# Node groups six steps behind the messages, with their transposes and one-hot rows at other places of the step

**Trace summary.** The page is one execution under the profiler, slowest core; times in us unless marked ns, Lnnn a source line. Parts: engine busy times, 40 slices in busy tenths (PEclk is TensorE's granted clock), DMA queues, the critical chain, the costliest instruction groups (busy, mean ns, idle before and its releaser), DMA issues.

```text
span 1065.8 us, 23780 instructions
## 1 busy us (share of the span) xinstructions
PE 1020.0 (96%) x4903; PEld 574.1 (54%) x4903; DVE 958.3 (90%) x4368; ACT 887.2 (83%) x3251; POOL 731.8 (69%) x1282
## 2 busy tenths in 40 slices
PE   4899999999999999999999999999999999999976
PEld 2345555555555555555555555555555555555555
DVE  6999999999999999999999999999999999999972
ACT  6888888888888888888888888888888888888852
POOL 6887767676777777677777777677776767777320
PEclk9999999999999999999999999999999999999987
DMA  4445555556565564555555554655656556555562
GB/s 108 107 126 148 143 148 159 147 137 161 148 160 145 138 172 137 146 159 147 149 153 152 152 151 137 162 148 142 161 139 160 148 145 159 145 144 142 137 163 73
DMA packets 177888, 154.47 MB, mean 145 GB/s; under 512 B 17574, under 2 KB 150878, under 8 KB 177742
## 3 DMA queue, kind: packets, MB, share of 16 engines
q1 hardware_dynamic: 155885, 100.88, 33.6%
q0 software_dynamic: 20384, 51.32, 20.6%
q10 hardware_dynamic: 1472, 0.74, 0.3%
HBM read 101.31 MB, written 51.56 MB: 143 GB/s over the span
## 4 chain that ended last, share of the span: by engine, by line
PE 55%; ACT 29%; issue 9%; DVE 3%; POOL 3%; DMA 1%; ACTq 0%; POOLq 0%; DVEq 0%
PE y_ps L739 17%; PE y_ps L743 15%; PE win_ps L757 9%; PE win_ps L754 8%; ACT z L591 8%; ACT hw L625 7%; ACT h L609 6%; ACT h L602 6%; PE hT_ps L749 6%; ACT z L587 2%; POOL xg L543 2%; DVE sum_a L952 1%; DMA xg<-x,idx 1%; POOL u L490 1%; DVE sum_b L952 1%
## 5 line engine op out<-in xcount | busy, mean ns | idle before, releaser
L543 POOL DMA_INDIRECT xg<-x,idx x392 | 400.1, 1021 | 74.0 <-issue 34.6
L739 PE MATMUL y_ps<-w_all,hT 128*128 128x512 f32 x784 | 412.6, 608 | 4.3 <-DVE sum_a L952 4.0
L743 PE MATMUL y_ps<-w_all,hT 128*128 128x512 f32 x784 | 400.4, 592 | 0.0
L490 POOL TENSOR_TENSOR u<-z 128x128 f32<-128x128 f32 x392 | 182.3, 465 | 190.6 <-ACT z L591 186.6
L591 ACT ACTIVATE z<-y_ps,mix 128x128 f32<-128x128 f32 x784 | 245.2, 368 | 45.7 <-PE y_ps L743 45.4
L952 DVE SCALAR_TENSOR_TENSOR sum_b<-y_ps,mix,sum_b 128x128 f32<-128x128 f32 x784 | 267.0, 341 | 0.0
L743 PEld LDWEIGHTS y_ps<-w_all,hT 128*128 128x128 f32 x784 | 149.3, 190 | 187.9 <-issue 163.1
L587 ACT ACTIVATE z<-y_ps,mix 128x128 f32<-128x128 f32 x392 | 141.1, 360 | 96.2 <-PE y_ps L739 94.8
L952 DVE SCALAR_TENSOR_TENSOR sum_b<-y_ps,mix,z 128x128 f32<-128x128 f32 x392 | 134.7, 344 | 69.5 <-ACT z L587 68.7
L625 ACT ACTIVATE hw<-xw,shift,nrstd 128x128 f32<-128x128 f32 x391 | 191.3, 493 | 0.0
L739 PEld LDWEIGHTS y_ps<-w_all,hT 128*128 128x128 f32 x784 | 125.5, 190 | 78.5 <-issue 52.5
(11 more groups left out here) (99 smaller groups left out, 1156.7 us busy)
## 6 DMA issues: line engine op xcount, KB each, us to landing
seg<-msgs SPq DMA_DIRECT2D x391, 104.8 KB
msgs<-msg SPq DMA_DIRECT2D x98, 258.0 KB, 2.7
xw<-x POOLq DMA_DIRECT2D x97, 256.0 KB, 3.2
out<-res SPq DMA_DIRECT2D x97, 256.0 KB, 3.9
type_bc<-type_rows SPq DMA_DIRECT2D x56, 112.0 KB, 3.8
xg<-x,idx POOLq DMA_INDIRECT x392, 3.1
w_all<-weight ACTq DMA_DIRECT2D x1, 512.0 KB, 8.2
dst_i<-dst ACTq DMA_DIRECT2D x1, 196.0 KB, 2.5
```

Of the source, the lines that this page charges most:

```text
L490: nc.gpsimd.tensor_tensor(u[:, r, :], z[:, r, 0, :], z[:, r, 1, :], ALU.add).then_inc(s_u, 1)
L543: nc.gpsimd.indirect_dma_start(xg[:, q, j, :], None, x, bass.IndirectOffsetOnAxis(ap=idx[:, q, j:j + 1], axis=0)).then_inc(s_gather[q * G ...
L739: nc.tensor.matmul(y_ps[2 * t % 5][:, :, :], hT[:, q, j, :], w_all[:, B // 2:B, :], start=True, stop=True).then_inc(s_y_high, 1)
L743: nc.tensor.matmul(y_ps[(2 * t + 1) % 5][:, :, :], hT[:, q, j, :], w_all[:, 0:B // 2, :], start=True, stop=True).then_inc(s_y, 1)
```

**Old kernel.**

| | before |
|---|---|
| time, median of 3 (lowest to highest) | 1063.93 us (1062.38 to 1064.87) |
| profiled execution, its own time | 1067.6 us |
| its span | 1065.8 us |
| TensorE matmul busy | 1020.0 us, 96% |
| VectorE busy | 958.3 us, 90% |
| ScalarE busy | 887.2 us, 83% |
| GpSimd busy | 731.8 us, 69% |
| mean granted TensorE clock | 0.99 of full |

**Computes.**

```python
def reference(x, src, dst, etype, norm, weight, w_comp, loop_weight, h_bias):   # N = E = 50000, D = F = 128
    h = maximum(layernorm(x), 0)                      # 32 relations, 8 bases
    W_rel = einsum('rb,bdf->rdf', w_comp, weight)
    agg = segment_sum(h[src] * norm, etype * N + dst) # (relation, node, 128)
    out = einsum('rnd,rdf->nf', agg, W_rel) + h_bias + h @ loop_weight
    return x + relu(out)
```

**Modification.** The node groups run six steps behind the messages instead of nine, and a window needs two stored edge groups instead of three. On the sync engine the segment load stands in front of the message store of the iteration. On TensorE the window transposes stand behind the second pair of products instead of the first, directly in front of the window sums of the group one before; ScalarE's copy of them moves behind the second half of the edge ReLUs. On VectorE the one-hot rows stand in front of the results, in the middle of the step, instead of at its end.

```diff
--- before.py
+++ after.py
@@ -39,16 +39,16 @@
 HRING = 2
 HALF = P // 2
 SEG_P = 104
-AHEAD = 3
-X_AT = 4
-SEG_AT = 4
-REL_AT = 8
-STATS_AT = 5
-STD_AT = 6
-RELU_AT = 7
-TURN_AT = 8
-SUMS_AT = 9
-OUT_AT = 8
+AHEAD = 2
+X_AT = 2
+SEG_AT = 2
+REL_AT = 6
+STATS_AT = 2
+STD_AT = 3
+RELU_AT = 4
+TURN_AT = 5
+SUMS_AT = 6
+OUT_AT = 5
 MODE_STORE = 40
 SPAN = 8
 CROWD_STEP = 18
@@ -425,13 +425,13 @@
                     sp.dma_start(out[(NW - 1) * P:N, :], res[0:LAST, r, LAST_FULL, :]).then_inc(n_out[r], 16)
 
             for g in range(NGW + OUT_AT):
+                if node_group(g, SEG_AT) is not None:
+                    load_windows(g - SEG_AT)
                 if g < NG:
                     store_messages(g, g // RING, g % RING)
                 if g == MODE_STORE:
                     sp.wait_ge(s_mode, 1)
                     sp.dma_start(mode, mode_i[:, :]).then_inc(s_table, 16)
-                if node_group(g, SEG_AT) is not None:
-                    load_windows(g - SEG_AT)
                 if node_group(g, OUT_AT) is not None:
                     store_results(g - OUT_AT)
 
@@ -665,12 +665,12 @@
                                          scale=1.0 / D).then_inc(s_std, 1)
                 if node_group(g, STD_AT) is not None:
                     window_std(g - STD_AT)
-                if node_group(g, TURN_AT) is not None:
-                    window_hT(g - TURN_AT)
                 window(0)
                 mixing(1)
                 if here:
                     normalised(range(G // 2, G))
+                if node_group(g, TURN_AT) is not None:
+                    window_hT(g - TURN_AT)
                 window(1)
                 mixing(2)
                 if here:
@@ -777,9 +777,9 @@
                         products(g - 1, (q - 1) % RING, j)
 
                 messages(0)
+                messages(1)
                 if node_group(g, TURN_AT) is not None:
                     window_transposes(g - TURN_AT)
-                messages(1)
                 if node_group(g, SUMS_AT) is not None:
                     window_sums(g - SUMS_AT)
                 messages(2)
@@ -1096,6 +1096,8 @@
                     nc.vector.reciprocal(rstd[:, q, :], std[:, q, :]).then_inc(s_rstd, 1)
                 if more:
                     means(g + 1, (q + 1) % RING)
+                if node_group(g, TURN_AT) is not None:
+                    window_rows(g - TURN_AT)
                 if node_group(g, SUMS_AT) is not None:
                     window_results(g - SUMS_AT)
                 tile_slot(g, n, q, 2, False)
@@ -1119,8 +1121,6 @@
                     window_shift(g - STD_AT)
                 if node_group(g, STATS_AT) is not None:
                     window_means(g - STATS_AT)
-                if node_group(g, TURN_AT) is not None:
-                    window_rows(g - TURN_AT)
                 if 0 < g <= ROW_STEPS:
                     row_step(g - 1)
                 if g == CROWD_STEP + 1:
```

**Forecast.** TensorE was taken to bound the steady part, though only nearly. From 1064 us, steady steps -24, tail -20 and head +8 gave 1028 us, between 1012 and 1048 us.

**Effect.** Run time went down by 4.1%.

| | before | after |
|---|---|---|
| time, median | 1064.4 us | 1020.9 us (1019.5 to 1024.3) |
| ratio, 95% interval | | 0.9588 (0.9563 to 0.9614) |
| profiled span | 1065.8 us | 1020.1 us |
| start of step 9 | 95.4 us | 102.1 us |
| steps 9 to 97 | 915.2 us, 10.40 a step | 883.3 us, 10.03 a step |

The last three rows are read from the start of ScalarE's copy of the edge transposes (L680), which stands once in every step with edge work; "behind that" is from its last start to the end of the span. By them the head grew by 6.8 us, the steady steps shrank by 31.9 and the tail by 20.6 (taken before rounding): together the 45.7 us of the two spans.

What follows compares the result with a forecast made beforehand.

Steps and rivals of the forecast that it cites:

- TensorE's own step is 10.04 us, and the wait of the transposes vanishes when they stand behind the second pair: Steady steps: TensorE alone needs 10.04 us of 10.35; transposes about 1.7 us later no longer wait for ScalarE's last node ReLU.
- The steady gain is 0.27 us a step, 24 us in all: Steady steps: of the 0.31 us difference in step length, 0.27 us saved over some 90 steps, -24 us.
- The one-hot rows fill VectorE's regular idle time of 0.74 us a step: VectorE, steady steps: rows of about 0.6 us mostly fill the 0.74 us idle before a sum that waits for ScalarE.
- Head, 8 us more: Before the steady part: three more groups of node work, some 3 us each, enter a busy VectorE, +8 us.
- Tail, 20 us less, by five groups left instead of eight: After VectorE's last messages: five groups remain instead of eight, only two loads follow the last store, 20 us less.
- No new wait from the shorter lag: Slots, rings and message store to segment load: whole microseconds stay spare in every step, so no new wait.
- The way to a slower kernel: VectorE's rows and results delay the third sum slot 0.6 us; step 10.6 us, time near 1076 us; slower given 0.05.

**Why the prediction was right, and where its terms were off.**

The kernel became faster by 43.5 us (1064.4 to 1020.9 us, ratio 0.9588, 0.9563 to 0.9614); 1028 us was forecast, with a range of 1012 to 1048 us that held the time.

**The main cause** is the place of the window transposes, with ScalarE's copy of them; the steady steps give 31.9 us of the 45.7 us between the two profiled spans. Before, the transposes stood behind the first pair of products, where they waited for a node ReLU that ScalarE does last in its step, behind work that itself waits for TensorE. This ring, 5.2 us over ScalarE and 5.2 us over TensorE, kept TensorE standing for about 0.3 us a step, and a step took 10.40 us. Behind the second pair the ReLU has been done for 1.5 us: the step is 10.03 us and TensorE is busy 400.00 us of 400. With them put back in the changed kernel, the step was 10.40 us again and the kernel took 1054.8 us; moved alone in the kernel before, they gave the step of 10.03 us and 1035.3 us (ratio 0.973, 0.9682 to 0.9778). In all eight combinations of the three parts the step follows this part alone.

Step by step:

- *TensorE's own step is 10.04 us, and the wait of the transposes vanishes when they stand behind the second pair.* Right: 10.03 us, and the wait fell from 83.3 us in 86 steps to one of 1.9 us.
- *The steady gain is 0.27 us a step, 24 us in all.* The mechanism was right and the size too small. The gap between the two step lengths had been read as 0.31 us, from a count of matmul records, and then discounted to 0.27. The step of before is 10.40 us by the starts of one instruction per step, so the gap is 0.37 us, and it came in full: 31.9 us. The count misled because its stretch ends in the middle of a step. A step has 50 records, but 24 of them, the window sums, run in 2 us of it; the same 400 us begun 1 to 10 us later hold 1915 to 1937 records, which would be steps of 10.33 to 10.44 us. The recurring start of one instruction is the better clock.
- *The one-hot rows fill VectorE's regular idle time of 0.74 us a step.* This failed as an argument for the steady part. VectorE's work is the same wherever the rows stand. In the kernel before, the rows moved alone left that wait at 60.6 us in all (63.4 before) and the step at 10.40 us. In the changed kernel it fell to 0.40 us a step (35.2 us in 87); with the rows put back alone it was 0.59 us (52.1 in 88), and the step still 10.03 us. So the rows take about half of what the wait lost, and the step does not depend on it.
- *Head, 8 us more.* Right in sign and nearly in size: 6.8 us, since three more groups of node work enter steps that had been 8 to 10 us long.
- *Tail, 20 us less, by five groups left instead of eight.* The number came out (20.6 us) by luck, since it priced the groups by a tail that was slow for two further reasons. Before, a group's rows stood behind the results of the group before, which waited for its sums, and the next sums waited for the rows; and TensorE's granted clock was at half for part of that tail. Each group then took 5.0 us; with the rows in front and the clock at 1.00 it took 3.4 us, and the tail was 11.8 us shorter with the lag left at nine. By the estimate from the sums' durations a little over half of that is the clock. The lag alone, whose tail also kept the full clock, takes 20.1 us off the tail, and both together 20.6: the gains overlap. Where the rows are in front already, five groups instead of eight are worth only about 8 us (43.5 to 35.7 us, and 42.8 to 34.7 us with the transposes moved too).
- *No new wait from the shorter lag.* Right for the steady steps. In the tail one shows: with six steps of lag the loads of the last two groups wait for the last message store, and GpSimd stood 9.46 us for the first of them, where its longest such wait was 5.79 us before. The next to last sums then came 4.6 us behind the ones before them instead of 3.3 us.
- *The way to a slower kernel: rows and results hold back the next products, a step of 10.6 us.* It did not come. With the rows moved alone the step stayed 10.40 us, with the transposes moved too it was 10.03 us.

So the lag of six steps instead of nine brings nearly nothing once the two places are moved: the places alone, at lag nine, measured a ratio of 0.9595 (0.9571 to 0.9618) against 0.9588. What the lag saves in the tail (8.1 us) it pays in the head (7.1 us). In the kernel with the old places it is worth about 1% (0.9903).

The Trainium skill's page "Perfetto Trace Analysis" (section Optimization Strategy) advises looking for gaps on the engine that should be saturated, and for the dependency behind them, so that it can start or be met sooner. This case agrees on where to look: the standstill at one instruction, with the slightly longer pitch behind it, was 0.35 of the 0.37 us between the two step lengths. What was done about it differs: the dependency was left as it was, and the waiting instruction was moved later.

**What to carry to other kernels.**

In a software pipeline find the recurring standstill of the busiest engine and ask whether the waiting instruction may stand later in the same step; if its result is needed only one step on, the move is free, here worth 3%. Judge the steady steps and the tail apart: in the tail the engines have nothing to put between, and an order that costs nothing in full steps (here the one-hot rows behind the results) becomes a serial ring. Read the granted clock there too, before a slow tail is put down to its waits alone. A shorter lag moves node work from the tail into the head, so count what the head pays for it.

**What the runs showed of the hardware.**

In the tail of the kernel before, the granted clock of TensorE fell from 1.00 to 0.50, that is from its 2.4 to its 1.2 GHz level, after a stretch in which TensorE was busy 3.30 of 5 us and in which its longest idle time was 1.70 us; the first half of the window sums then took 2.05 us instead of 1.13 us, and the second half 1.91 to 1.98 us instead of 1.10 us. With only the rows moved, the clock stayed at 1.00 in the same stretches. It stayed there also with only the lag changed, although TensorE was busy just 2.98 and 3.24 of 5 us, so when it falls can't be told from the busy time of such stretches:

```profile
1030.00:1035.00 5.00, 2.98 (x30) 2.40 (x30) 4.00 (x19) 3.32 (x9) 0.91 (x3) 1.00 0.41 111
1035.00:1040.00 5.00, 3.24 (x32) 2.50 (x31) 2.66 (x10) 2.52 (x7) 0.00 (x0) 1.00 0.53 145
```

The kernel after is not free of it either: the chain of its last groups holds one first half at the lower clock, behind the long wait for the last loads (start, us, what):

```profile
998.09 9.43 issue
...
1009.30 2.04 PE win_ps L754 x8
```

The window sums of the kernel with only the lag changed followed each other every 3.8 us at the full clock (1032.75 to 1047.95 us in four intervals), against 5.0 us before and 3.4 us with the rows in front. Taken from there, the ring would be 0.4 us of the 1.6 us a group, where the durations of the sums gave 0.7 us; both are estimates, and the first compares kernels that differ in their lag. The Trainium skill's page "TensorE: Matmul & The Clock Gate" (section What's actually happening) describes a gate that grants TensorE full or half rate by its recent activity; the two levels, and durations that grew from 1.13 to 2.05 us at the lower one, agree with it.
